# Four small operations between the scan runs: from the queue of GpSimd to that of VectorE

## The chip, the cores and the metric

The kernel runs as one program on all 8 cores of a Trainium2 chip; every core works on 4 of the 32 images and no core talks to another. The metric is the device time in microseconds (us) of the slowest core. The engines of a core are TensorE (PE, its weight loads PEld), VectorE (DVE), ScalarE (ACT), GpSimd (POOL) and SyncE (SP), which here only issues transfers. Each engine executes its own queue in order and waits on semaphores.

## The reference, cut to what matters

An image of 64 x 64 pixels with 64 channels is cut into 4 x 4 patches; an attention inside each patch gives 256 tokens h of 64 channels. Then `h = h + attn(layernorm(h))`, where `attn` is two selective scans one after the other (forward, then backward over the flipped and normed output of the first) plus a convolution with a GELU, and at last a mixture of 16 experts with the best two picked. The four operations that the change moves belong to the selective scan:

```
xi, z = split(x @ in_w.T + in_b);  xi = silu(xi)
proj  = xi @ xp_w.T + xp_b
dt    = softplus(proj[:, :128] + dt_b);  B = proj[:, 128:256];  C = proj[:, 256:]
for t in tokens:                       # state h: heads x 16 x 16
    h = h * exp(dt[t] * A) + dt[t] * xi[t] * B[t]
    y[t] = sum_n(h * C[t])
y = (y + xi * D_skip) * silu(z);  out = y @ out_w.T + out_b
```

## The kernel before, in words

The work of a core falls into the attention (about the first 88 us of the span), four scan runs, and the experts (from about 254 us). A **run** r is one direction for two of the four images: runs 0 and 1 are forward, runs 2 and 3 backward; run r + 2 starts from the output of run r. A tile of a run is 128 partitions by `WIDE` = 512 columns (two images by 256 tokens). The 128 x 16 state rows make 16 **pieces** of such a tile, worked on as `PAIRS` = 8 pairs (pair 7 is scanned as two single pieces).

For each pair k of a run the engines do this:

- SyncE lands dt, copied over 128 partitions, from a DRAM buffer (`land_dt`, L1443) into one of 8 landing slots.
- ScalarE forms the decay exp(dt * A) from it (`decay`, L1076).
- TensorE spreads dx = dt * xi over the partitions into PSUM (`spread_dx`, L814). It may overwrite a PSUM bank when the scan of four pieces ahead is done.
- DVE multiplies by B (`inject`, L1234) and scans along the tokens (`scan`, L1242).
- GpSimd multiplies the states by C (`times_c`, L1182), in `PIECES` order, each after its scan.
- TensorE sums the states into y (`sum_states`, L833) for pieces 0 to 3, 4 to 7, 8 to 11 in this run and for the last four at the start of the next run, behind the first spreads of dx.

Beside this, the next run is prepared. Where each step stands is written by hand in the tables `PE_AT`, `ACT_AT`, `DVE_AT` and `POOL_AT`: a step with the number k is put behind pair k in that engine's queue (behind piece group k on GpSimd). The order for run r + 1, while run r is scanned, is this:

- y of run r - 1 is gated on DVE (`gated`, L1250, behind pair 0), projected on TensorE (`project_out`, L844), squared on ScalarE (`square`, L1004, behind decay pair 3), averaged on TensorE (L785), turned into 1/sigma on ScalarE (`inverse_root`, L1010 and L1012), and DVE scales the new x (`scale`, L1224, behind pair 1).
- TensorE projects x to xi and z (L795), ScalarE applies SiLU (L1020, L1028), TensorE projects xi (L803), ScalarE does the softplus as relu(v) + ln(1 + exp(-|v|)) (`softplus`, L1037 to L1045; the logarithm L1045 comes last), behind decay pair 3 in run 0 and pair 4 in runs 1 and 2.
- The **chain of dt and dx** is made by `tower_chain`: the sum of the two parts of the softplus gives dt (`add_dt`, L974), its product with xi gives dx (`times_xi`, L981), ScalarE rounds dx to bf16 (`part_high`, L1059), the remainder is taken (`part_rest`, L985), rounded by ScalarE (`part_middle`, L1063), and the low part is taken (`part_low`, L989). For run 0 DVE does the four operations ahead of the scans, for runs 1 to 3 GpSimd does them.
- SyncE saves dt to DRAM (L1432), lands pair 0 of it, stacks the three parts of dx for TensorE (`stack_dx`, L1452), waits for their arrival, and only then issues the landings of pairs 1 to 7:

```
    for r in range(4):
        save_dt(r)
        land_dt(r, 0)
        stack_dx(r)
        sp.wait_ge(S("dx_rows"), 48 * (r + 1))
        for i in range(1, PAIRS):
            land_dt(r, i)
```

The four operations all read and write tiles of the arena in SBUF; injection and scan have one of their inputs in PSUM (`dx_bank`). In run 3 GpSimd also splits the experts' weights (L1187), and DVE works out the routing (L1299 to L1343) between its pairs.

Of the kernel before, what the change touches and what calls it, by code (L numbers as in the profile page):

```python
# [59 lines left out]
    {"square": 4, "root": 4},  # L60
]
DVE_AT = [
    {},
    {"gated": 0, "scale": 1},
    {"gated": 0, "scale": 1},
    {"gated": 0, "add": 1, "scale": 2, "logits": 3, "second": 4, "tokens": 4, "weights": 5, "parts": 5},
]
POOL_AT = [
    {"dt": 2, "rest": 3, "low": 4},
    {"dt": 2, "rest": 3, "low": 4, "conv": 6},  # L70
    {"dt": 2, "rest": 3, "low": 4},
    {"low_weights": (0, 1, 2, 3)},
]

# [80 lines left out]
def attention_and_tower(core, xin, params, bsel, rsel, weights, out):  # L155
# [50 lines left out]
    with nc.Block() as block:  # L206
# [17 lines left out]
        def _(pool):  # L224
# [32 lines left out]

            schedule(step)
            tower_gpsimd(pool, core, t, tower_sem)

        @block.scalar
# [496 lines left out]
def wide(view, n, w):  # L758

    at = n * WIDE % view.shape[-1]  # L760
    return view[:, at:at + w * WIDE]


def by_seq(view):
    return view.rearrange("p (s t) -> p s t", t=T)
# [203 lines left out]
def tower_chain(engine, t, S):  # L969

    def add_dt(r):
        engine.wait_ge(S("dt_ln"), r + 1)
        engine.wait_ge(S("dt_relu"), r + 1)
        engine.tensor_tensor(t.dt, t.dt, t.soft, ALU.add).then_inc(S("dt"), 1)  # L974

    def times_xi(r):
        engine.wait_ge(S("dt"), r + 1)
        engine.wait_ge(S("xi"), r + 1)
        if r >= 1:
            engine.wait_ge(S("dx_part"), 3 * r)  # L980
        engine.tensor_tensor(t.dx, t.dt, t.xi[r % 2], ALU.mult).then_inc(S("dx"), 1)  # L981

    def part_rest(r):
        engine.wait_ge(S("dx_part"), 3 * r + 1)
        engine.tensor_tensor(t.rest, t.dx, t.parts[0], ALU.subtract).then_inc(S("dx_rest"), 1)  # L985

    def part_low(r):
        engine.wait_ge(S("dx_part"), 3 * r + 2)
        engine.tensor_tensor(t.parts[2], t.rest, t.parts[1], ALU.subtract).then_inc(S("dx_part"), 1)  # L989

    return add_dt, times_xi, part_rest, part_low
# [179 lines left out]

def tower_gpsimd(pool, core, t, S):

    add_dt, times_xi, part_rest, part_low = tower_chain(pool, t, S)

    def times_c(r, k, w):
        n = SP * r + k
        pool.wait_ge(S("scan"), n + w)
        if k == 0:
            pool.wait_ge(S("c_out"), r + 1)  # L1180
        part = wide(t.state, n, w).rearrange("p (k c) -> p k c", c=WIDE)
        pool.tensor_tensor(part, part, t.cm[r % 2].unsqueeze(1).to_broadcast([128, w, WIDE]), ALU.mult).then_inc(S("ch"), w)  # L1182

    def low_weights(i, n):
        cols = slice(i * 2 * EXPERTS * HID // n, (i + 1) * 2 * EXPERTS * HID // n)
        pool.wait_ge(S("w_split"), 1)
        pool.tensor_tensor(t.w_low[:, cols], core.w_raw[:, cols], t.w_high[:, cols], ALU.subtract).then_inc(S("w_split"), 1)  # L1187

    def add_conv():
        pool.wait_ge(S("conv_gelu"), 1)  # L1190
        pool.tensor_tensor(core.h[:, :], core.h[:, :], t.conv, ALU.add).then_inc(S("conv_added"), 1)

    pool.wait_ge(core.sem("h_out"), 1)
    pool.memset(by_seq(t.decay)[:, :, 0:1], 0.0).then_inc(S("starts"), 1)
    for r in range(4):
        at = POOL_AT[r]
        for i, (k, w) in enumerate(PIECES):
            times_c(r, k, w)
            if i == at.get("dt"):
                add_dt(r + 1)  # L1200
                times_xi(r + 1)
            if i == at.get("rest"):
                part_rest(r + 1)
            if i == at.get("low"):
                part_low(r + 1)
            if i == at.get("conv"):
                add_conv()
            if i in at.get("low_weights", ()):
                low_weights(i, len(at["low_weights"]))


def tower_vector(dve, core, t, S):

    add_dt, times_xi, part_rest, part_low = tower_chain(dve, t, S)
    p, x, h = core.p, core.x[:, :], core.h[:, :]

    def scale(i):

        dve.wait_ge(S("rstd"), i + 1)
        j = i % 2  # L1220
        out, bias = half(x, j), 0.0
        if i in (2, 3):
            out, bias = half(x, j)[:, ::-1], core.cols[:, 5:6]
        dve.scalar_tensor_tensor(out, t.norm_banks(i)[0], bias, t.rstd[i % 2], ALU.add, ALU.mult)\  # L1224
           .then_inc(S("x_ready"), 1)

    def inject(r, i):

        n = SP * r + 2 * i
        if i == 0:  # L1230
            dve.wait_ge(S("b_out"), r + 1)
        dve.wait_ge(S("dx_mm"), n + 2)
        pair = wide(t.dx_bank, n, 2).rearrange("p (k c) -> p k c", c=WIDE)
        dve.tensor_tensor(pair, pair, t.bm[r % 2].unsqueeze(1).to_broadcast([128, 2, WIDE]), ALU.mult).then_inc(S("inject"), 2)  # L1234

    def scan(r, k, w):
        n = SP * r + k
        dve.wait_ge(S("decay"), n + w)
        dve.wait_ge(S("inject"), n + w)
        if n >= STATES and n % 4 == 0:  # L1240
            dve.wait_ge(S("y_mm"), (n - STATES) // 4 + 1)
        dve.tensor_tensor_scan(wide(t.state, n, w), wide(t.decay, n, w), wide(t.dx_bank, n, w), 0.0, ALU.mult, ALU.add)\  # L1242
           .then_inc(S("scan"), w)

    def gated(r):
        dve.wait_ge(S("y_mm"), 4 * r + 4)
        dve.wait_ge(S("z"), r + 1)
        if r >= 1:
            dve.wait_ge(S("centred" if r < 3 else "o_mm"), 2 + r if r < 3 else 1)
        dve.tensor_tensor(t.gate, t.y_bank[r % 2], t.zs[r % 2], ALU.mult).then_inc(S("gated"), 1)  # L1250

    def convolve():

        dve.wait_ge(S("x_ready"), 2)
        dve.tensor_scalar(t.conv, x, p("conv_w", 1, 1), None, ALU.mult).then_inc(S("conv"), 1)
        dve.wait_ge(S("conv"), 1)
        after, before = by_seq(t.conv)[:, :, 1:T], by_seq(t.conv)[:, :, 0:T - 1]
        dve.scalar_tensor_tensor(after, by_seq(x)[:, :, 0:T - 1], p("conv_w", 0, 1), after, ALU.mult, ALU.add)\
           .then_inc(S("conv"), 1)
        dve.wait_ge(S("conv"), 2)  # L1260
        dve.scalar_tensor_tensor(before, by_seq(x)[:, :, 1:T], p("conv_w", 2, 1), before, ALU.mult, ALU.add)\
           .then_inc(S("conv"), 1)
# [101 lines left out]
    def rest():  # L1364
        add_dt(0)
        times_xi(0)
        part_rest(0)
        part_low(0)
        scale(1)
        convolve()  # L1370
        for r in range(4):
            at = DVE_AT[r]
            for k in range(PAIRS):
                inject(r, k)
                for piece, w in PIECES:
                    if piece // 2 == k:
                        scan(r, piece, w)
                if k == at.get("gated"):
                    gated(r - 1)
                if k == at.get("add"):  # L1380
                    add_backward(2)
                if k == at.get("scale"):
                    scale(r + 1)
                if k == at.get("logits"):
                    logits(0)
                    pick_top(t.top, t.first)
                if k == at.get("second"):
                    pick_second(0)
                if k == at.get("tokens"):
                    tokens_low(0)  # L1390
                if k == at.get("weights"):
                    weigh(0)
                if k == at.get("parts"):
                    split_dispatch(0)
        for e in range(EXPERTS):
            if e == DVE_LAST["gated"]:
                gated(3)
            if e == DVE_LAST["add"]:
                add_backward(3)
            if e == DVE_LAST["scale"]:  # L1400
                scale(5)
            if e == DVE_LAST["logits"]:
                logits(1)
                pick_top(t.top, t.first)
            if e == DVE_LAST["second"]:
                pick_second(1)
            if e == DVE_LAST["tokens"]:
                tokens_low(1)
            if e == DVE_LAST["weights"]:
                weigh(1)  # L1410
            if e == DVE_LAST["parts"]:
                split_dispatch(1)
            if e > 0:
                weigh_hidden(e - 1)
            gate_hidden(e)
        for e in range(EXPERTS):
            weigh_hidden(EXPERTS + e - 1)
            gate_hidden(EXPERTS + e)
            if e == 2:
                add_experts(0)  # L1420
        weigh_hidden(2 * EXPERTS - 1)
        add_experts(1)
# [153 lines left out]
```

## Time and profile before

| what | value |
|---|---|
| time, 3 runs | 332.34, 332.5 (median), 332.78 us |
| time of the profiled execution | 330.1 us |
| span of its slowest core (core 7) | 328.3 us |
| spans of all cores | 323.1 to 328.3 us |
| DVE busy | 240.2 us (73%) |
| TensorE busy | 214.1 us (65%) |
| ScalarE busy | 148.9 us (45%) |
| GpSimd busy | 120.0 us (37%) |
| mean granted TensorE clock, core 7 | 0.793 |

The span runs from the first to the last instruction of the slowest core; the time of the execution also holds what lies around it. Busy shares are means over three stages with different limits. In rows of the timeline the columns are start, duration (of the whole group where xN stands at the end), engine, line, operation, what is written from what, and in brackets the idle time of the engine before it with what ended it. All times inside the trace are microseconds from the start of core 7's span.

### The profile page before, as it was taken

Reading aid. Unit: us, or ns where it says so; the run is one execution under the profiler, and the core shown is the slowest. Engines: PE = TensorE matmul, PEld = TensorE weight load, DVE = VectorE, ACT = ScalarE, POOL = GpSimd, SP = SyncE. Lnnn points to the kernel's source line nnn. Section 1 sums busy time; section 2 is a strip of 40 time slices with the busy share of each in tenths; the row PEclk is TensorE's granted clock in tenths of the full one; section 3 lists DMA queues with packets and bytes.
Section 4 is the critical chain, followed back from the end, with each engine's and each line's share of the span. In section 5 each row is a group of like instructions: output and inputs, shape, how many; then the busy total and the mean of one; then the engine's idle time right before and its main releaser. Section 6 shows DMA issues by size and latency. Waiting matters only on the chain.

```text
span 328.3 us, 2677 instructions; the slowest of 8 cores (323.1 to 328.3 us)
## 1 busy us (share of the span) xinstructions
PE 214.1 (65%) x836; PEld 73.8 (22%) x836; DVE 240.2 (73%) x267; ACT 148.9 (45%) x220; POOL 120.0 (37%) x68
## 2 busy tenths in 40 slices
PE   0199996963684465558636674455034799899993
PEld 0162342320232111004101230012000133233331
DVE  0644639799853599895995699697999657997773
ACT  2412783226382197835951687155202137452330
POOL 0027022032300258953598529979523500000000
PEclk9999999975787559565955598569555699999998
DMA  7999100000006865299046924495000000000000
GB/s 169 278 365 328 59 0 0 1 0 1 2 32 112 189 194 155 52 236 212 29 111 148 240 66 112 114 237 131 0 0 0 0 0 3 0 0 18 0 0 18
DMA packets 9342, 29.66 MB, mean 90 GB/s; under 512 B 1040, under 2 KB 3056, under 8 KB 8944
## 3 DMA queue, kind: packets, MB, share of 16 engines
q1 hardware_dynamic: 9328, 29.49, 34.4%
q8 instruction: 6, 0.10, 0.1%
q14 instruction: 8, 0.07, 0.1%
HBM read 26.60 MB, written 1.31 MB: 85 GB/s over the span
## 4 chain that ended last, share of the span: by engine, by line
PE 34%; DVE 24%; DMA 14%; ACT 13%; issue 8%; POOL 4%; SPq 1%; DVEq 0%; ACTq 0%; POOLq 0%
DMA arena<-dt_rows 8%; PE psum L596 6%; DVE arena L1242 5%; PE psum L892 4%; PE psum L876 4%; PE psum L877 4%; ACT arena L1076 3%; DMA arena<-in_xin 3%; DVE psum L1234 3%; DMA arena<-arena 3%; PE psum L884 3%; PE psum L544 2%; DVE arena L455 2%; POOL arena L1182 1%; DVE arena L1306 1%
## 5 line engine op out<-in xcount | busy, mean ns | idle before, releaser
L1182 POOL TENSOR_TENSOR arena<-arena 128x1024 f32<-128x1024 f32 (+1 forms) x36 | 75.6, 2110 | 65.1 <-DVE arena L1242 59.7
L1242 DVE TENSOR_TENSOR_SCAN arena<-arena,psum 128x1024 f32<-128x1024 f32 (+1 forms) x36 | 73.3, 2047 | 8.0 <-ACT arena L1076 3.3
L1076 ACT ACTIVATE arena<-arena,neg_a 128x510 f32<-128x510 f32 x64 | 42.0, 710 | 42.6 <-DMA arena<-dt_rows 40.9
L814 PE MATMUL psum<-arena,rsel 96*128 96x512 bf16 x64 | 27.4, 536 | 38.0 <-DVE arena L1242 34.3
L1234 DVE TENSOR_TENSOR psum<-psum,arena 128x1024 f32<-128x1024 f32 x32 | 38.9, 1215 | 11.6 <-PE psum L814 11.6
L833 PE MATMUL psum<-arena,pack 128*32 128x512 f32 x128 | 26.3, 908 | 24.0 <-POOL arena L1182 24.0
L1107 ACT ACTIVATE arena<-psum 128x512 f32<-128x512 f32 x32 | 18.8, 597 | 37.7 <-PE psum L877 37.6
L1350 DVE TENSOR_TENSOR arena<-psum,arena 128x512 f32<-128x512 f32 x32 | 22.0, 688 | 10.6 <-ACT arena L1107 9.1
L876 PE MATMUL psum<-arena 128*128 128x512 f16 x64 | 25.0, 390 | 5.1 <-DVE arena L1242 5.1
L877 PE MATMUL psum<-arena 128*128 128x512 f16 x64 | 24.8, 387 | 0.0
L1355 DVE TENSOR_TENSOR arena<-psum,arena 128x512 f32<-128x512 f32 x32 | 22.1, 690 | 2.4
L892 PE MATMUL psum<-arena,w 128*64 128x256 f32 x128 | 20.7, 404 | 0.5 <-DVE arena L1355 0.5
L814 PEld LDWEIGHTS psum<-arena,rsel 96*128 96x128 bf16 x64 | 5.2, 112 | 66.7 <-DVE arena L1242 49.3
L596 PE MATMUL psum<-arena,wv_folded 128*128 128x512 f32 x32 | 16.8, 663 | 1.2 <-ACT arena L304 0.7
L596 PE MATMUL psum<-arena,wk_folded 128*128 128x512 f32 x32 | 15.7, 629 | 2.5 <-DVE arena L430 2.5
L304 ACT ACTIVATE arena<-psum 128x1024 f32<-128x1024 f32 x8 | 8.2, 1023 | 16.0 <-PE psum L596 16.0
L803 PE MATMUL psum<-arena,pack 128*128 128x512 f32 x24 | 14.2, 703 | 1.6 <-ACT arena L1020 1.6
L247 POOL TENSOR_TENSOR arena<-arena 128x1024 f32<-128x1024 f32 x2 | 4.7, 2355 | 27.4 <-ACT arena L325 27.4
L884 PE MATMUL psum<-arena,sel 64*128 64x256 f16 x64 | 12.7, 279 | 1.4 <-DVE arena L1355 1.4
L447 DVE TENSOR_TENSOR arena<-psum,arena 128x1024 f32<-128x1024 f32 x8 | 9.6, 1212 | 4.0 <-PE psum L596 4.0
L231 POOL TENSOR_TENSOR arena<-arena 128x2048 f32<-128x2048 f32 x1 | 4.5, 4545 | 21.8 <-DMA arena<-in_xin 21.8
L795 PE MATMUL psum<-x_norm,pack 128*128 128x256 f32 x32 | 10.2, 470 | 3.5 <-DVE x_norm L1224 3.5
(172 smaller groups left out, 327.1 us busy)
## 6 DMA issues: line engine op xcount, KB each, us to landing
arena<-dt_rows SPq DMA_DIRECT2D x32, 512.0 KB, 7.5
arena<-in_xin SPq DMA_DIRECT2D x8, 512.0 KB, 11.8
w_raw<-in_wmoe SPq DMA_DIRECT2D x1, 2048.0 KB, 23.5
arena<-arena SPq DMA_DIRECT2D x12, 128.0 KB, 4.5
pack<-in_params SPq DMA_DIRECT2D x1, 1178.0 KB, 16.6
sel<-in_ffn SPq DMA_DIRECT2D x1, 1056.0 KB, 24.9
dt_rows<-arena SPq DMA_DIRECT2D x4, 256.0 KB, 2.0
w<-in_w SPq DMA_DIRECT2D x1, 512.0 KB, 26.5
```

What stands on the lines that cost most here:

```text
L596: mm = pe.matmul(dst[:, b * BANK:(b + 1) * BANK], weights, source[:, b * BANK:(b + 1) * BANK], start=True, stop=True)
L814: pe.matmul(wide(t.dx_bank, n, 1), core.rsel[:, 128 * j:128 * j + 128], t.rows[r % 2][0:96, m * WIDE:(m + 1) * WIDE], start=True, stop=Tru ...
L833: mm = pe.matmul(t.y_bank[r % 2][32 * m:32 * m + 32, :], p("ysel", 32 * j, 32), wide(t.state, 4 * quad + m, 1), start=False, stop=(j == 3))
L876: pe.matmul(bank[n % 2], t.w_high[:, at:at + HID], t.tokens[j], start=True, stop=False)
L877: pe.matmul(bank[n % 2], t.w_low[:, at:at + HID], t.tokens[j], start=False, stop=True).then_inc(S(name), 1)
L884: mm = pe.matmul(t.d_bank[n % 2][:, q * T:(q + 1) * T], core.sel[0:64, at:at + 128], t.dispatch[j][0:64, :], start=True, stop=True)
L892: mm = pe.matmul(t.y_bank[j][64 * q:64 * q + 64, 0:T], core.w3[:, 64 * e:64 * e + 64], t.hidden[n % HIDDENS][:, q * T:(q + 1) * T], start= ...
L1076: act.activation(by_seq(wide(t.decay, n, 1))[:, :, 1:T], by_seq(wide(t.landing, n, 1))[:, :, 1:T], ACT.Exp, scale=core.neg_a[:, at:at + 1] ...
L1182: pool.tensor_tensor(part, part, t.cm[r % 2].unsqueeze(1).to_broadcast([128, w, WIDE]), ALU.mult).then_inc(S("ch"), w)
L1234: dve.tensor_tensor(pair, pair, t.bm[r % 2].unsqueeze(1).to_broadcast([128, 2, WIDE]), ALU.mult).then_inc(S("inject"), 2)
L1242: dve.tensor_tensor_scan(wide(t.state, n, w), wide(t.decay, n, w), wide(t.dx_bank, n, w), 0.0, ALU.mult, ALU.add)\
L1355: dve.tensor_tensor(t.hidden[n % HIDDENS], t.d_bank[n % 2], t.hidden[n % HIDDENS], ALU.mult).then_inc(S("hidden"), 1)
```

## The change

The sum, the product, the remainder and the low part for runs 1 to 3 leave GpSimd's queue, where they stood behind the products of piece groups 2, 2, 3 and 4, and stand in DVE's queue behind the scans of pairs 3, 3, 4 and 5. The instructions themselves, their operands and their semaphores are the same.

```
 DVE_AT = [
-    {},
-    {"gated": 0, "scale": 1},
-    {"gated": 0, "scale": 1},
+    {"dt": 3, "rest": 4, "low": 5},
+    {"gated": 0, "scale": 1, "dt": 3, "rest": 4, "low": 5},
+    {"gated": 0, "scale": 1, "dt": 3, "rest": 4, "low": 5},
...
 POOL_AT = [
-    {"dt": 2, "rest": 3, "low": 4},
-    {"dt": 2, "rest": 3, "low": 4, "conv": 6},
-    {"dt": 2, "rest": 3, "low": 4},
+    {},
+    {"conv": 6},
+    {},
...
 def tower_gpsimd(pool, core, t, S):
-    add_dt, times_xi, part_rest, part_low = tower_chain(pool, t, S)
...
             times_c(r, k, w)
-            if i == at.get("dt"):
-                add_dt(r + 1)
-                times_xi(r + 1)
-            if i == at.get("rest"):
-                part_rest(r + 1)
-            if i == at.get("low"):
-                part_low(r + 1)
...
                 if k == at.get("gated"):
                     gated(r - 1)
+                if k == at.get("dt"):
+                    add_dt(r + 1)
+                    times_xi(r + 1)
+                if k == at.get("rest"):
+                    part_rest(r + 1)
+                if k == at.get("low"):
+                    part_low(r + 1)
                 if k == at.get("add"):
                     add_backward(2)
```

## Rows read from the trace of the kernel before

**Rows 1.** The page's first line.

```profile
span 328.3 us, 2677 instructions; the slowest of 8 cores (323.1 to 328.3 us)
```

**Rows 2.** Groups of instructions, shapes apart: line, operation, count, busy us, mean ns.

```profile
L974 DVE TENSOR_TENSOR arena<-arena 128x512 f32<-128x512 f32 x1 | 0.7, 693 | 1.2 <-ACT arena L1045 1.2
...
L1312 DVE TENSOR_TENSOR arena<-arena 128x64 f32<-128x64 f32 x4 | 0.9, 225 | 0.1
```

**Rows 3.** Who waited for whom, 114 to 232 us: total us, times, longest.

```profile
DVE x_norm L1224 <- ACT arena L1012: 7.8, 3, 3.9
...
DVE psum L1234 <- PE psum L814: 6.0, 3, 3.0
```

**Rows 4.** Timeline of run 0, pairs 3 to 7.

```profile
122.25 2.29 DVE L1242 TENSOR_TENSOR_SCAN arena<-arena,psum 128x1024 f32<-128x1024 f32 x1 [0.51 <-ACT arena L1076]
...
123.86 0.63 ACT L1045 ACTIVATE arena<-arena 128x512 f32<-128x512 f32 x1
...
124.45 1.21 DVE L1234 TENSOR_TENSOR psum<-psum,arena 128x1024 f32<-128x1024 f32 x1
...
129.34 2.29 DVE L1242 TENSOR_TENSOR_SCAN arena<-arena,psum 128x1024 f32<-128x1024 f32 x1
...
132.89 1.15 POOL L989 TENSOR_TENSOR arena<-arena 128x512 bf16<-128x512 f32 x1
...
139.44 1.23 DVE L1234 TENSOR_TENSOR psum<-psum,arena 128x1024 f32<-128x1024 f32 x1 [0.71 <-PE psum L814]
```

**Rows 5.** Timeline, from run 0 to run 1, up to the scaling.

```profile
136.85 12.46 SPq L1443 DMA_DIRECT2D arena<-dt_rows  x7
...
144.18 0.81 PE L844 MATMUL psum<-arena,wo_centred 128*64 128x256 f32 x4
...
147.44 1.33 ACT L1076 ACTIVATE arena<-arena,neg_a 128x510 f32<-128x510 f32 x2 [0.92 <-DMA arena<-dt_rows]
...
148.68 0.45 ACT L1004 ACTIVATE arena<-psum,cols 128x256 f32<-128x256 f32 x1
...
151.31 0.48 DVE L1224 SCALAR_TENSOR_TENSOR x_norm<-psum,cols,arena 128x256 f32<-128x256 f32 x1 [3.90 <-ACT arena L1012]
```

**Rows 6.** Timeline of run 1, pairs 3 to 5, and the next boundary.

```profile
156.68 2.29 DVE L1242 TENSOR_TENSOR_SCAN arena<-arena,psum 128x1024 f32<-128x1024 f32 x1
...
160.72 0.63 ACT L1045 ACTIVATE arena<-arena 128x512 f32<-128x512 f32 x1
...
163.84 2.29 DVE L1242 TENSOR_TENSOR_SCAN arena<-arena,psum 128x1024 f32<-128x1024 f32 x1
...
169.73 1.16 POOL L989 TENSOR_TENSOR arena<-arena 128x512 bf16<-128x512 f32 x1
...
176.29 1.23 DVE L1234 TENSOR_TENSOR psum<-psum,arena 128x1024 f32<-128x1024 f32 x1 [3.00 <-PE psum L814]
...
187.81 0.48 DVE L1224 SCALAR_TENSOR_TENSOR x_norm<-psum,cols,arena 128x256 f32<-128x256 f32 x1 [2.34 <-ACT arena L1012]
```

**Rows 7.** Timeline of run 2, pair 3, and the first injection of run 3.

```profile
193.17 2.29 DVE L1242 TENSOR_TENSOR_SCAN arena<-arena,psum 128x1024 f32<-128x1024 f32 x1
...
196.49 0.63 ACT L1045 ACTIVATE arena<-arena 128x512 f32<-128x512 f32 x1
...
212.05 1.23 DVE L1234 TENSOR_TENSOR psum<-psum,arena 128x1024 f32<-128x1024 f32 x1 [2.26 <-PE psum L814]
```

**Rows 8.** Timeline of run 3: DVE's routing beside GpSimd's products.

```profile
229.57 2.34 POOL L1182 TENSOR_TENSOR arena<-arena 128x1024 f32<-128x1024 f32 x1 [0.43 <-DVE arena L1242]
...
229.83 2.16 DVE L1306 TENSOR_TENSOR arena<-arena 128x64 f32<-128x64 f32 x1
...
232.03 2.04 DVE L1308 TENSOR_TENSOR arena<-arena,pack 128x64 f32<-128x64 f32 x1
...
238.13 0.20 DVE L1316 SCALAR_TENSOR_TENSOR arena<-arena 128x64 f32<-128x64 f32 x1
...
238.36 2.35 POOL L1182 TENSOR_TENSOR arena<-arena 128x1024 f32<-128x1024 f32 x1 [4.37 <-DVE arena L1242]
```

## The prediction, made before the changed kernel had run

> **What bounds the kernel now.** I began with the page: the profiled execution spans 328.3 us [rows 1]. Its shares of busy time say little here, because the change touches only the stretch of the four scan runs, so I read the waits of that stretch next, and then its timeline in order. VectorE (DVE) stands still in two places only: 7.8 us in all before the scaling of a new x, waiting for ScalarE, and 6.0 us before the first injection of a run, waiting for TensorE's L814 [rows 3]. Everywhere else in that stretch DVE works back to back: injection 1.21 us, scan 2.29 us, one pair every 3.55 us, each instruction starting about 0.08 us before the one ahead ends (124.45 against 122.25 + 2.29 = 124.54) [rows 4]. So DVE's stream sets the time, plus two waits per run boundary. The question is what feeds these waits.
>
> The second is fed through a long loop. The low part of dx for run 1 is done on GpSimd (POOL) at 132.89 + 1.15 = 134.04 [rows 4]. 2.81 us later, at 136.85, SyncE issues the seven further landings of dt, which stand behind the arrival of dx's rows in its queue; they come one after the other, ScalarE's decay of pair 3 waits for the last it needs until 147.44, and only behind it in ScalarE's order come the square (148.68) and the root, so that the scaling starts at 151.31 after 3.90 us of idle DVE [rows 5]. In run 1 the same (low part ends 170.88). The scaling moves with the end of the low part as long as DVE and TensorE reach it earlier than that, which leaves 3.90 us of room at the first boundary and 2.34 us at the second [rows 5, 6]. TensorE's room is the way from run 0's output projection (it starts at 144.18) to the square at 148.68. From the scaling hangs the next projection, and from that the logarithm (L1045) that the sum of dt needs.
>
> **The change, part by part.** Removed from POOL: per run four operations, of which the low part's takes 1.15 us [rows 4]. POOL's products of pairs 3 and 4 come earlier; nobody on DVE waits for them except through TensorE at the end of a run, where 0.71, 3.00 and 2.26 us of waiting stand [rows 4, 6, 7]. Those 6.0 us are all that can be won there, and DVE uses them up itself: it gains four operations per run at 0.69 us [rows 2]; the wait of the product for the sum costs 0.04 us (as 232.03 after 229.83 + 2.16 [rows 8]), and each hand-over to the next queued instruction gives 0.08 us back. That is 1.34 us for sum and product, 0.61 us for the remainder, 0.61 us for the low part: 2.56 us per run. SyncE's queue keeps its order; its save of dt and its landings follow the sum and the low part wherever these end.
>
> The move adds a wait: on DVE the sum stands behind scan pair 3 and waits for the logarithm. Queued behind it are injection and scan of pairs 4 to 7, and with them everything. The logarithm ends at 124.49 in run 0, when the scan ends at 124.54: no wait [rows 4]. In run 1 it ends at 161.35, the scan at 158.97: 2.38 us of new idle time [rows 6]. In run 2 it ends at 197.12, the scan at 195.46: 1.66 us [rows 7]. On POOL the same wait cost DVE nothing.
>
> There is a second new cost. These operations have both inputs in SBUF. Where DVE ran such an operation beside a POOL product, it did not finish before the product: L1306 took 2.16 us instead of the 0.22 us of its shape and ended at 231.99, 0.08 us after POOL's at 231.91; the next one, L1308, was held again by POOL's next instruction (2.04 us) [rows 2, 8]. Injection and scan, with one input in PSUM, keep 1.21 and 2.29 us beside POOL [rows 4, 6]. From the same rows a held operation ends at POOL's end plus its own time less 0.15 us, thus + 0.54 us for one of 0.69. A product of POOL starts 0.14 us after the scan it reads, and an operation queued directly behind a scan comes ahead of it: L1316 at 238.13 took 0.20 us, POOL began at 238.36 [rows 8]. So remainder and low part go free, as they stand directly behind scans 4 and 5. The product with xi does not: it starts 0.04 us after the sum ends, and POOL's product of pair 3 has been due since 124.68. No row shows POOL held by DVE, so I bound this: nothing (2.17 us less), or POOL at the sum's end, 125.22. I take the second; the rows nearest to it are L1306 and L1308, where POOL got in ahead of a dependent chain twice. The Trainium skill, page "SBUF — State Buffer", section "Who interferes with whom", says that a VectorE instruction with two SBUF inputs and a GpSimd instruction that reads SBUF exclude each other for a whole instruction, whichever starts first. By it the product starts at 125.22 and the sum of the whole change is the 5.3 us below; if only DVE were ever held, POOL would start at 124.68 and the total be about 4.8 us. The trace shows the one direction and is silent on the other.
>
> Run 0: sum 124.53 to 125.22, POOL's product to 125.22 + 2.35 = 127.57, product with xi to 128.11, injection of pair 4 at 128.03 instead of 124.45, + 3.58. With the remainder + 4.19, scan 5 ends at 131.63 + 4.19 = 135.82, the low part at 135.74 + 0.69 = 136.43 against 134.04: + 2.39. Scans end at 138.73 + 4.80 = 143.53. The first injection of run 1 moves from 139.44 to 143.45, + 4.0. With that, DVE reaches the scaling at 151.31 - 3.90 + 4.0 = 151.4, and the output projection starts at 148.2, still ahead of the square; the landings put the scaling at 151.31 + 2.39 = 153.7. The boundary swallows the rest and leaves + 2.39.
>
> Run 1: logarithm 163.74, sum and product from 163.78 (POOL's product of pair 3 runs 161.50 to 163.85 and no longer holds them), injection of pair 4 at 165.12 instead of 158.89, + 6.23; with the remainder + 6.84; low part ends at 166.13 + 6.84 - 0.08 + 0.69 = 173.58 against 170.88, + 2.70. Next scaling + 2.70. Scans end at 176.29 - 3.00 + 7.45 = 180.74, so the first injection of run 2 is at 180.66, + 4.37; DVE is at the scaling at 187.81 - 2.34 + 4.37 = 189.8, and the scaling comes at 190.5: the wait swallows the difference again.
>
> Run 2: logarithm 199.82; POOL's product of pair 3 runs 198.30 to 200.65, holds the sum to 201.19; product with xi to 201.92; injection of pair 4 + 6.46. Then 0.61 + 0.61: + 7.68 at the end of the scans, which was 212.05 - 2.26 = 209.79 and becomes 217.5. The first injection of run 3 starts then, 5.3 us after 212.05. Run 3 waits once more before its scaling (7.8 - 3.90 - 2.34 = 1.5 us), but that wait begins with DVE's own adding of run 2's output, so it moves along and swallows nothing; the experts behind it are a chain too. **Sum: + 5.3 us**, on the profiled execution 330.1 to 335.4. The runs shown have a median of 332.5, 2.4 us above the profiled one; I carry the difference over: 337.8 us.
>
> **The rivals.**
> 1. *The port does not matter.* With no holding anywhere the same working gives + 0.23, + 0.53 at the scalings and + 2.5 us at the end: 335.0 us. With the holding only of run 2's sum, the product in run 0 going free because DVE's two operations are 0.04 us apart, 0.64 us more: + 3.2 us, 335.7 us. For it: no row shows POOL held by DVE. Against: rows 8 for the principle.
> 2. *POOL gets in ahead of the remainder or the low part.* A held one costs 2.35 - 0.15 + 0.08 = 2.3 us, and one ahead of the low part moves the landings too. Held once in the three runs: + 7.6 us, 340.1 us. Against: L1316; for: the lead is only 0.2 us.
> 3. *Faster: the landings leave earlier.* POOL now does remainder and low part late, behind products of 2.35 us, and on DVE they stand directly behind scans 4 and 5. If the sum had not to wait for the logarithm, run 1's low part would end at 166.13 + 1.34 + 0.61 - 0.08 + 0.69 = 168.7 instead of 170.9, scaling, projection and logarithm of run 2 would come 2.0 us earlier, and at the first injection of run 3 it would be - 1.9 + 2.56 - 2.26 = - 1.6 us: 330.9 us. It decides where the logarithm ends less than some 0.7 us after scan 3, and nothing is held in run 0; the rows have 2.38 and 1.66 us. The logarithm would have to come faster from the scaling than in the trace; between runs 1 and 2 that way differs by 0.7 us (161.35 - 151.31 = 10.0, and 9.3), too little.
> 4. *No change:* the 13.8 us of waits take all of it. That needs the low part not to move, and the new wait at the end of run 2, the last, to be met by its 2.26 us alone: 2.56 + 1.66 is more.
>
> **From these to the numbers.** A change of this kernel under 0.2% (0.7 us) can't be told from none. Forecast + 5.3 us (with its variant at 4.8): 0.52. Rival 1: 0.25. Rival 2: 0.12. Rival 3: 0.06. Rival 4: 0.05. The range of the likeliest case alone is 336.8 to 338.8 (0.7 us for the speed of the way to the logarithm). The overall range leaves out rivals 3 and 4 and the repeated form of 2: 334.6 to 340.2 us. Faster 0.06, same 0.05, slower 0.89.
>
> **What the profile after would show.** Right: DVE idle before L974 in runs 1 and 2 (some 2.4 and 1.7 us), released by ScalarE L1045; L981 of run 0 at some 2.9 us instead of 0.69, L974 of run 2 at about 1.3; no idle time of DVE before L1234 at the run boundaries; the scalings still waiting, 2 to 2.5 us each at the first two boundaries; L985 and L989 at 0.69. The low part ends 2 to 3 us later in each run. Wrong: every one of the twelve operations at 0.69 (rival 1), an L985 or L989 above 2 us (rival 2), the first landings of runs 2 and 3 issued earlier than before (rival 3). The prediction fails if the scaling no longer hangs on the landings, or if TensorE's way to the logarithm changes its speed by a microsecond or more.

## The result and the profile after

| kernel | median us | runs | ratio to before, 95% interval |
|---|---|---|---|
| before | 332.42 | 332.21 to 332.78 (4) | |
| changed | 337.42 | 336.73 to 338.78 (4) | 1.0154, 1.0116 to 1.0192 |

The changed kernel is slower by 5.0 us (1.5%); forecast were + 5.3 us and 337.8 us. (A ratio is formed from the runs in the faster of the chip's two states alone, and need not equal the quotient of the medians.) Its page, beside [rows 1]: the span grew, the same 2677 instructions are executed, DVE has 12 more of them (279 against 267) and GpSimd 12 fewer (56 against 68).

```profile
span 334.9 us, 2677 instructions; the slowest of 8 cores (327.7 to 334.9 us)
...
PE 219.2 (65%) x836; PEld 73.5 (22%) x836; DVE 253.9 (76%) x279; ACT 149.0 (44%) x220; POOL 108.5 (32%) x56
```

DVE's busy time grew by 13.7 us, yet twelve operations of 0.69 us are 8.3 us. The groups of the page's core (core 5), with shapes apart, say where part of the rest is: L981 has a mean of 1202 ns, L974 one of 863, because one of their four executions each is long (2.73 and 1.37 us) while the other three take 0.69: 2.7 us in all. Another 3.7 us stand in L416, in the attention, ahead of everything that the change touches: it takes 6.4 us here and 2.7 on the page's core before, but 5.3 to 6.7 on the seven other cores before.

```profile
L981 DVE TENSOR_TENSOR arena<-arena 128x512 f32<-128x512 f32 x4 | 4.8, 1202 | 0.1
L974 DVE TENSOR_TENSOR arena<-arena 128x512 f32<-128x512 f32 x4 | 3.5, 863 | 5.4 <-ACT arena L1045 5.4
```

The slowest core is another one than before, and the cores start run 0 at different times. Core 7 of the changed kernel reaches scan pair 3 of run 0 within 0.1 us of core 7 before (122.19 against 122.25), so from here on its rows are read against [rows 3 to 7]. (In the changed kernel the injection is L1225, the scan L1233, GpSimd's product L1180, the scaling L1215.) Its waits of DVE, from 105 to 245 us, as total, times and longest:

```profile
DVE arena L974 <- ACT arena L1045: 5.2, 2, 3.3
DVE psum L1225 <- PE psum L814: 4.7, 1, 4.7
DVE x_norm L1215 <- ACT arena L1012: 3.3, 3, 1.5
```

Beside [rows 3] the scaling's waits have gone from 7.8 to 3.3 us, the 6.0 us before the first injections of runs 1 to 3 are gone (the 4.7 us that stand here belong to run 0's own first injection), and 5.2 us of waiting for the logarithm are new. Timeline of run 0, against [rows 4]:

```profile
122.19 2.29 DVE L1233 TENSOR_TENSOR_SCAN arena<-arena,psum 128x1024 f32<-128x1024 f32 x1 [0.79 <-ACT arena L1076]
124.47 0.69 DVE L974 TENSOR_TENSOR arena<-arena 128x512 f32<-128x512 f32 x1
124.62 2.75 POOL L1180 TENSOR_TENSOR arena<-arena 128x1024 f32<-128x1024 f32 x1 [1.85 <-DVE arena L1233]
125.19 2.73 DVE L981 TENSOR_TENSOR arena<-arena 128x512 f32<-128x512 f32 x1
127.85 1.22 DVE L1225 TENSOR_TENSOR psum<-psum,arena 128x1024 f32<-128x1024 f32 x1
...
131.40 0.67 DVE L985 TENSOR_TENSOR arena<-arena 128x512 f32<-128x512 f32 x1
...
131.63 2.67 POOL L1180 TENSOR_TENSOR arena<-arena 128x1024 f32<-128x1024 f32 x1 [4.25 <-DVE arena L1233]
...
135.54 0.67 DVE L989 TENSOR_TENSOR arena<-arena 128x512 bf16<-128x512 f32 x1
...
143.25 1.21 DVE L1225 TENSOR_TENSOR psum<-psum,arena 128x1024 f32<-128x1024 f32 x1
```

This is the held operation, and both directions of it. The sum runs alone from 124.47 to 125.16. GpSimd's product of pair 3 is due at 124.62 and is recorded for 2.75 us instead of 2.35: it stood until the sum was done. The product with xi comes 0.03 us behind the sum, finds GpSimd in between, and needs 2.73 us; it ends 0.55 us after GpSimd. All eight cores show 2.72 or 2.73 us here. The remainder and the low part, directly behind their scans, come first and take 0.67 us; now GpSimd is the one held, 2.67 us instead of 2.35. The first boundary, against [rows 5], and the two chains that follow, against [rows 6, 7]:

```profile
139.04 12.06 SPq L1441 DMA_DIRECT2D arena<-dt_rows  x7
...
149.23 1.33 ACT L1076 ACTIVATE arena<-arena,neg_a 128x510 f32<-128x510 f32 x2 [0.81 <-DMA arena<-dt_rows]
150.47 0.45 ACT L1004 ACTIVATE arena<-psum,cols 128x256 f32<-128x256 f32 x1
150.97 0.70 PE L785 MATMUL psum<-arena,pack 128*128 128x256 f32 x2 [1.90 <-ACT arena L1004]
152.57 0.48 DVE L1215 SCALAR_TENSOR_TENSOR x_norm<-psum,cols,arena 128x256 f32<-128x256 f32 x1 [1.48 <-ACT arena L1012]
...
160.37 2.35 POOL L1180 TENSOR_TENSOR arena<-arena 128x1024 f32<-128x1024 f32 x1 [1.18 <-DVE arena L1233]
161.46 0.63 ACT L1045 ACTIVATE arena<-arena 128x512 f32<-128x512 f32 x1
...
162.12 1.16 DVE L974 TENSOR_TENSOR arena<-arena 128x512 f32<-128x512 f32 x1 [1.89 <-ACT arena L1045]
...
188.85 0.48 DVE L1215 SCALAR_TENSOR_TENSOR x_norm<-psum,cols,arena 128x256 f32<-128x256 f32 x1 [0.40 <-ACT arena L1012]
...
199.11 0.63 ACT L1045 ACTIVATE arena<-arena 128x512 f32<-128x512 f32 x1
199.78 0.69 DVE L974 TENSOR_TENSOR arena<-arena 128x512 f32<-128x512 f32 x1 [3.27 <-ACT arena L1045]
...
216.66 1.21 DVE L1225 TENSOR_TENSOR psum<-psum,arena 128x1024 f32<-128x1024 f32 x1
```

The landings are issued 2.2 us later than before (139.04 against 136.85), the scaling comes 1.3 us later, the next one 1.0 us later; and the first injection of run 3 stands 4.6 us later, without a wait.

### The profile page after: what moved, and what is told of

It is laid out like the page before. It is cut to its first block, busy times and chain, and to the rows that moved or that the text cites. A ratio compares the mean times of both kernels' runs of the same rounds, so it can differ in the third digit from the quotient of the medians.

```text
span 334.9 us, 2677 instructions; the slowest of 8 cores (327.7 to 334.9 us)
## 1 busy us (share of the span) xinstructions
PE 219.2 (65%) x836; PEld 73.5 (22%) x836; DVE 253.9 (76%) x279; ACT 149.0 (44%) x220; POOL 108.5 (32%) x56
## 4 chain that ended last, share of the span: by engine, by line
PE 32%; DVE 29%; DMA 13%; ACT 13%; issue 9%; SPq 1%; POOL 1%; DVEq 0%; ACTq 0%; POOLq 0%
DMA arena<-dt_rows 8%; DVE arena L1233 6%; PE psum L596 5%; PE psum L892 5%; PE psum L876 5%; PE psum L877 4%; DVE psum L1225 4%; ACT arena L1076 3%; DMA arena<-in_xin 3%; PE psum L884 3%; DMA arena<-arena 3%; DVE arena L416 2%; DVE arena L455 2%; PE psum L544 2%; DVE arena L1297 1%
## 5 line engine op out<-in xcount | busy, mean ns | idle before, releaser
L1180 POOL TENSOR_TENSOR arena<-arena 128x1024 f32<-128x1024 f32 (+1 forms) x36 | 78.0, 2171 | 88.1 <-DVE arena L1233 82.2
L1233 DVE TENSOR_TENSOR_SCAN arena<-arena,psum 128x1024 f32<-128x1024 f32 (+1 forms) x36 | 73.4, 2047 | 8.1 <-ACT arena L1076 3.4
L814 PE MATMUL psum<-arena,rsel 96*128 96x512 bf16 x64 | 29.3, 548 | 54.5 <-DVE arena L1233 51.8
L1225 DVE TENSOR_TENSOR psum<-psum,arena 128x1024 f32<-128x1024 f32 x32 | 39.0, 1218 | 4.6 <-PE psum L814 4.6
L833 PE MATMUL psum<-arena,pack 128*32 128x512 f32 x128 | 28.3, 975 | 10.4 <-POOL arena L1180 10.4
L814 PEld LDWEIGHTS psum<-arena,rsel 96*128 96x128 bf16 x64 | 4.8, 106 | 87.5 <-DVE arena L1233 77.3
L596 PE MATMUL psum<-arena,wk_folded 128*128 128x512 f32 x32 | 16.9, 671 | 3.6 <-DVE arena L430 3.6
L795 PE MATMUL psum<-x_norm,pack 128*128 128x256 f32 x32 | 10.4, 478 | 3.5 <-DVE x_norm L1215 3.5
L552 PE MATMUL psum<-arena,pack 128*128 128x128 f32 x6 | 1.6, 448 | 16.1 <-DVE arena L377 16.1
```

Of the source, the lines that this page charges most:

```text
L596: mm = pe.matmul(dst[:, b * BANK:(b + 1) * BANK], weights, source[:, b * BANK:(b + 1) * BANK], start=True, stop=True)
L814: pe.matmul(wide(t.dx_bank, n, 1), core.rsel[:, 128 * j:128 * j + 128], t.rows[r % 2][0:96, m * WIDE:(m + 1) * WIDE], start=True, stop=Tru ...
L833: mm = pe.matmul(t.y_bank[r % 2][32 * m:32 * m + 32, :], p("ysel", 32 * j, 32), wide(t.state, 4 * quad + m, 1), start=False, stop=(j == 3))
```

## The experiments

All ratios are to the kernel before on the same chip; its median was 332.1 us in the first group of four, 332.3 in the second and 332.5 in the last three.

| what | median us | ratio, 95% interval |
|---|---|---|
| changed, GpSimd's product waits for dx | 334.75 | 1.0086, 1.0059 to 1.0113 |
| only the chain in run 0 on DVE | 334.67 | 1.0046, 1.0010 to 1.0083 |
| changed, softplus earlier | 336.65 | 1.0116, 1.0060 to 1.0173 |
| only sum and product on DVE | 334.11 | 1.0044, 1.0012 to 1.0075 |
| before, square and root earlier | 329.11 | 0.9886, 0.9826 to 0.9945 |
| changed, square and root earlier | 335.38 | 1.0109, 1.0072 to 1.0146 |
| changed, chain one pair later | 341.08 | 1.0239, 1.0171 to 1.0307 |
| only remainder and low part on DVE | 334.94 | 1.0068, 1.0035 to 1.0101 |
| changed, product waits and softplus earlier | 334.73 | 1.0062, 1.0035 to 1.0088 |
| changed, all three | 332.19 | 0.9995, 0.9973 to 1.0017 |
| before, square, root and softplus earlier | 328.27 | 0.9870, 0.9827 to 0.9912 |

**GpSimd out of the way.** In `tower_gpsimd`:

```
         for i, (k, w) in enumerate(PIECES):
+            if k == 6 and r < 3:
+                pool.wait_ge(S("dx"), r + 2)
             times_c(r, k, w)
```

> The changed kernel, but in runs 0 to 2 GpSimd's product of pair 3 also waits until the product with xi is done, so it can't be in the port then. Holding theory: L981 of run 0 falls from 2.73 to 0.69 us, L974 never exceeds 0.69, the low part of run 0 comes about 2.0 us earlier, the scaling behind it 1.3 to 2.0 us earlier, and this is carried to the end: 335.4 to 336.1 us against 337.4. Rival (only DVE's own work and the wait for the logarithm cost, a held operation is swallowed by the wait before the scaling): 337.4 us, unchanged.

334.75 us, the holding theory's side and 0.65 us below its range. In the trace L981 takes 0.69 us on every core and no L974 is longer. Timeline of its slowest core:

```profile
125.19 0.69 DVE L974 TENSOR_TENSOR arena<-arena 128x512 f32<-128x512 f32 x1
125.92 0.69 DVE L981 TENSOR_TENSOR arena<-arena 128x512 f32<-128x512 f32 x1
126.74 2.35 POOL L1180 TENSOR_TENSOR arena<-arena 128x1024 f32<-128x1024 f32 x1 [3.59 <-DVE arena L981]
```

A wait added on the other engine makes the kernel faster by 0.7% of the time before. By the ratios 2.3 us of the 5.0 are the holding, by the medians 2.3 as well (+ 5.0 against + 2.7); the two intervals together leave some 0.7 to 3.8 us.

**Only run 0.** `DVE_AT[0]` keeps the chain, the tables of runs 1 and 2 go back to those of before.

> Only the chain for run 1 (worked on in run 0) is on DVE; the chains for runs 2 and 3 stay on GpSimd. No wait for the logarithm exists in run 0, so this prices DVE's 2.56 us plus the held product. Theory (what is left is the shift of the first scaling, through the landings of dt, and nothing later swallows it): scaling 1.3 to 2.4 us later, 333.7 to 334.8 us. Rival A (the 3.9 us of waiting before the scaling swallow all): 332.4 us. Rival B (all of DVE's new time is added, 4.7 us): 337 us.

The median is + 2.6 us, the ratio gives 1.5 us with an interval from 0.3 to 2.8, which fits the theory's 1.3 to 2.4. Rival B (+ 4.7) is excluded; rival A (no change) lies just outside the interval. The first boundary swallows part of the held product and of DVE's 2.56 us, and not all.

**Softplus earlier.**

```
-    {"square": 3, "root": 3, "silu": 3, "softplus": 4, "parts": 6},
+    {"square": 3, "root": 3, "silu": 3, "softplus": 3, "parts": 6},
```

(for runs 1 and 2)

> The changed kernel with ScalarE's softplus of runs 1 and 2 placed ahead of the decay of pair 4 instead of behind it. Theory (DVE waits in order for the logarithm): the logarithm ends 0.7 to 1.3 us earlier in each of the two runs, DVE's wait before L974 shrinks by as much, and the gain of run 1 reaches the next scaling through the low part: 335.0 to 336.2 us. Rival (the decay of pair 4 becomes late, and scan 4 waits for it): 337.4 us, unchanged.

336.65 us: less than the theory's gain, and its interval (1.0060 to 1.0173) also holds the 1.0154 of the changed kernel. The waits say why:

```profile
L974 DVE TENSOR_TENSOR arena<-arena x4: 691/1029/1367, 95.9 to 200.4; 128x512 f32<-128x512 f32 x4
...
  ACT arena L1045: 4.2, 3
```

From the scaling to the end of the logarithm it now takes, averaged over the cores, 9.3 us in run 1 and 9.4 in run 2, after 9.7 and 10.5 in the changed kernel. But the logarithm now ends while GpSimd's product of pair 3 runs, on all eight cores in run 1 and on seven in run 2, and a held L974 takes up to 1.37 us. In the changed kernel this was so on six cores in run 1 and on one in run 2. So the mean L974 grows from 1.08 to 1.36 us in run 1 and from 0.77 to 1.23 in run 2: the holding takes back most of the first gain and nearly half of the second.

**Only sum and product, only remainder and low part.** The other two operations go back to GpSimd, behind the same products as before.

> Only the sum and the product with xi are on DVE; remainder and low part stay on GpSimd behind its products of pairs 3 and 4. Theory: the wait for the logarithm and the held product stay, but DVE carries 1.22 us less per run, and GpSimd's low part comes about 1 us earlier than DVE's behind scan 5: + 2.0 to + 2.8 us on before, 334.4 to 335.2 us. Rival (remainder and low part cost nothing on DVE, since they stand directly behind scans and bring the landings forward): 337.4 us or more.

> Only remainder and low part are on DVE (behind scans 4 and 5); sum and product stay on GpSimd. Theory: ScalarE's high part ends at 128.0, 164.9 and 200.7, where GpSimd's product of pair 3 runs, so the remainder waits and is held in all three runs and DVE loses 2.0, 4.9 and 4.2 us, of which the waits at the boundaries swallow the first two: + 1.5 to + 2.6 us on before, 333.9 to 335.0 us. Rival (their 1.22 us per run are hidden in the waits of 6.0 us before the first injections): 332.4 us.

334.11 and 334.94 us, the first just under its range by the theory, the second in it. Each half alone costs 0.4% and 0.7%, together 1.1%; the whole change costs 1.5%, which the intervals can't tell from that sum. For the second half the mechanism is another wait than for the first. Timeline of its slowest core, run 1:

```profile
165.49 5.12 POOL L1182 TENSOR_TENSOR arena<-arena 128x1024 f32<-128x1024 f32 x2
165.77 0.62 ACT L1059 ACTIVATE arena<-arena 128x512 bf16<-128x512 f32 x1
166.41 1.97 DVE L985 TENSOR_TENSOR arena<-arena 128x512 f32<-128x512 f32 x1 [2.46 <-ACT arena L1059]
```

DVE waits 2.46 us for ScalarE's high part and is then held by GpSimd's product. The remainder takes 1.96 to 1.99 us on all cores in all three runs.

**Square and root earlier, before and changed.**

```
-    {"square": 3, "root": 3, "silu": 3, "softplus": 4, "parts": 6},
+    {"square": 2, "root": 2, "silu": 3, "softplus": 4, "parts": 6},
```

> The kernel before, with ScalarE's square and root of runs 1 and 2 placed behind the decay of pair 2 instead of pair 3. Theory (the scaling hangs on the landing of pair 3 only by ScalarE's order): the scaling comes 2.1 us earlier at the first boundary, DVE's wait before it shrinks from 3.9 to under 2 us, and 1.5 to 1.8 us more at the second: 328.3 to 330.5 us against 332.4. Rival (the landings reach the scans anyway, scan of pair 2 or 3 waits for its decay instead): 332.4 us.

> The changed kernel with the same move of square and root. Theory (here DVE reaches the scaling only 1.5 and 0.4 us before it comes, as it has used up the rest of the wait itself): the gain is at most what is left of these waits, 1.3 to 2 us: 335.4 to 336.1 us, so the change costs more (6 to 7 us) once the boundary wait no longer swallows it. Rival (the landings set the boundary in both kernels alike): the same gain as in the kernel before, about 333.5 us.

329.11 and 335.38 us, both with the theory, the second at the lower edge of its range. On the kernel before it is a gain of 1.1%, which beats both kernels. Boundary of its slowest core (core 6), from the decay of pair 2 on, against [rows 5]:

```profile
145.78 1.33 ACT L1076 ACTIVATE arena<-arena,neg_a 128x510 f32<-128x510 f32 x2 [1.00 <-DMA arena<-dt_rows]
147.02 0.45 ACT L1004 ACTIVATE arena<-psum,cols 128x256 f32<-128x256 f32 x1
148.78 0.38 ACT L1010 ACTIVATE arena<-psum 128x256 f32<-128x256 f32 x1 [1.31 <-PE psum L785]
149.19 0.42 ACT L1012 ACTIVATE arena<-arena 128x256 f32<-128x256 f32 x1
149.52 1.31 ACT L1076 ACTIVATE arena<-arena,neg_a 128x510 f32<-128x510 f32 x2
149.64 0.48 DVE L1224 SCALAR_TENSOR_TENSOR x_norm<-psum,cols,arena 128x256 f32<-128x256 f32 x1 [2.17 <-ACT arena L1012]
```

The square follows the decay of pair 2 at once, and nobody misses the later decay of pair 3. In the changed kernel the same move leaves the square waiting for the output projection instead, because DVE brings the gated y later:

```profile
151.03 1.12 PE L844 MATMUL psum<-arena,wo_centred 128*64 128x256 f32 x4
152.21 0.47 ACT L1004 ACTIVATE arena<-psum,cols 128x256 f32<-128x256 f32 x1 [0.94 <-PE psum L844]
```

On seven of eight cores the square waits so at the first boundary (0.94 to 1.98 us), in the kernel before with the same move on one (0.17 us).

The distance between the two placements of the chain grows from 5.0 to 6.3 us by the medians and from 1.5% to 2.2% by the ratios. That part of the change's price had been hidden in the wait at the boundary fits these rows, but the times don't show it: the intervals, 0.4 and 0.7% to either side, also allow an equal distance.

**Chain one pair later.** In `DVE_AT[1]` and `[2]`, `"dt": 4, "rest": 5, "low": 6`.

> The changed kernel with the chain one pair later on DVE in runs 1 and 2 (behind scans 4, 4, 5, 6). The logarithm is done by then, so there is no wait for it. Theory (sum directly behind a scan comes ahead of GpSimd's product, but the product with xi is then held 2.73 us as in run 0, and the low part ends 3.4 us later, which moves the landings and the next scaling): slower, 338.5 to 340.5 us. Rival (the waits for the logarithm, 1.9 and 3.3 us, are the cost that counts): 333 to 335 us.

341.08 us, 3.7 above the changed kernel, on the theory's side and above its range by 0.6. Without any wait for the logarithm the kernel is slower still. But the wait was exchanged for a held product in both runs; no run has this later chain together with the waiting product of GpSimd, so the wait for the logarithm has no price of its own here. Run 1 of its slowest core:

```profile
165.98 0.67 DVE L974 TENSOR_TENSOR arena<-arena 128x512 f32<-128x512 f32 x1
166.21 2.65 POOL L1180 TENSOR_TENSOR arena<-arena 128x1024 f32<-128x1024 f32 x1 [1.25 <-DVE arena L1233]
166.68 2.73 DVE L981 TENSOR_TENSOR arena<-arena 128x512 f32<-128x512 f32 x1
...
177.10 0.67 DVE L989 TENSOR_TENSOR arena<-arena 128x512 bf16<-128x512 f32 x1
...
194.53 0.48 DVE L1215 SCALAR_TENSOR_TENSOR x_norm<-psum,cols,arena 128x256 f32<-128x256 f32 x1 [4.60 <-ACT arena L1012]
```

The product with xi is held as in run 0, the low part is late, and the scaling lets DVE wait 4.60 us for it.

**Combinations.**

> The changed kernel with both: GpSimd's product of pair 3 waits for the product with xi, and the softplus of runs 1 and 2 stands ahead of the decay of pair 4. With the softplus moved alone, the logarithm came earlier but fell inside GpSimd's product, and L974 took 1.36 us instead of 0.69. Theory (waiting for the logarithm and holding are two costs in series, and the second took back what the first gave): with the holding gone DVE's wait falls to about 1.7 us without an L974 over 0.69, 0.5 to 1.5 us below the kernel that has only the waiting product: 333.2 to 334.3 us. Rival (DVE's wait doesn't set the end any more): 334.7 us.

334.73 us is the rival's number and 0.4 us above the theory's range. The ratio is 1.0062, after 1.0086 for the waiting product alone, and the intervals overlap, so a small gain is neither shown nor excluded. In the trace the wait before L974 of run 1 falls to 1.7 to 1.9 us and no L974 is above 0.69, but that of run 2 stays near 3.1 us on four of eight cores, where the theory had 1.7.

> The changed kernel with all three: waiting product, earlier softplus, earlier square and root. Theory (what then stays of the change is DVE's 2.56 us per run and a wait for the logarithm that an in-order queue can't avoid): 331.2 to 333.2 us, still 2 us or more above the 329.1 us of the kernel before with the earlier square. Rival (with holding and late landings gone the operations are as well off on DVE): within 0.7 us of 329.1 us.

332.19 us, in the theory's range. The three repairs bring the change back to the time before, not below it, and the best version with the chain on DVE stays 3 us above the kernel before with only the square moved. A wait before L974 (1.7 to 3.1 us per run) and DVE's own work are what is left.

> The kernel before (chain on GpSimd) with the earlier square and root and the earlier softplus. Theory: on GpSimd the wait for the logarithm costs DVE nothing directly; GpSimd gets through its products up to 0.7 us earlier in each run, so TensorE's state sums ahead of the next run's first injection come earlier: 327.8 to 329.1 us. Rival (the decay of pair 4, now behind the softplus, makes scan 4 wait): 329.1 us or more, up to 331.

328.27 us, in the theory's range and the lowest time of all; whether it beats 329.11 the intervals don't tell. Its trace shows that the rival's wait is there too. DVE's waits on its slowest core, 110 to 245 us:

```profile
DVE arena L1242 <- ACT arena L1076: 8.5, 5, 2.8
DVE x_norm L1224 <- ACT arena L1012: 4.0, 3, 2.2
DVE psum L1234 <- PE psum L814: 2.0, 3, 0.7
```

Scan 4 of run 1 waits 1.84 to 2.24 us for its decay, and the first injections of runs 2 and 3 wait 0.6 us instead of 2.3 to 3.2: the wait moved forward within the run more than it went away.

This kernel and the one with all three repairs have the same two moves on ScalarE, and no operation of the chain is held in the latter (0.67 to 0.69 us on all cores). Between them stand 3.9 us (328.27 and 332.19; ratios 0.9870 and 0.9995). That is what the chain on DVE, with the wait added on GpSimd, still costs without the holding. Against the kernel before, with its longer waits at the boundaries, the waiting product alone had left 2.7 us.

## Why the prediction was right, and where its steps were off

The time was 0.4 us from the forecast and the sign and the mechanism were those of the forecast. The closeness of the sum is in part luck. On core 7 the first injection of run 3 moved by 4.6 us where 5.3 stood. Of its terms the shift of the second scaling was 1.0 us instead of 2.7, the wait for the logarithm in run 2 was 3.3 instead of 1.7, and the holding behind that wait was nothing instead of 0.6: the first two errors, 1.7 and 1.6 us, cancel. Moreover the prediction named as a sign of its failing that the way to the logarithm changes its speed by a microsecond or more, and in run 2 it did. Point by point, on core 7:

- **What bounds the kernel:** right in the main. "In two places only" was read too narrowly: in the same window DVE also waits 3.3 us for ScalarE's decay (2.76 at 114.78 and 0.51 at 122.25) and 1.21 us before L1250 at 181.22, for TensorE's sum of states (L833). The last one is still 1.04 us in the changed kernel. The scaling hangs on the landings by ScalarE's order. That had only been argued from the rows; moving the square alone shows it (329.11 us).
- **DVE's own work, 2.56 us per run:** right. Sum to next injection, without holding: 199.78 to 201.11 on core 7, 1.33 us, predicted 1.34.
- **The held product of run 0:** right. Predicted was 128.11 for its end, measured 125.19 + 2.73 = 127.92. The assumption that no row of before could show (GpSimd waits for DVE's sum, then DVE's product for GpSimd) is what the 2.75 us of GpSimd show, and the 2.73 us of L981 on all cores and the waiting product exclude rival 1.
- **Low part of run 0:** ends 136.21, + 2.2 us, predicted + 2.39.
- **"The landings put the scaling at 151.31 + 2.39":** the first mis-sized term. The seven landings were issued 2.2 us later but the decay of pair 3 started only 1.8 later (149.23 against 147.44), and TensorE's averaging L785 took 0.70 us instead of 1.22 (the granted clock around it was at its upper level, 1.00, after, and at its lower, 0.50, before). The scaling came + 1.3 us, and DVE waited 1.48 us for it where the prediction had 2 to 2.5. At the second boundary the low part was + 1.5 us (172.36 against 170.88) and the scaling + 1.0, where + 2.7 stood in the forecast, as it carried the first error on. DVE's wait there was only 0.40 us, and the output projection (185.03 + 1.12) ended 0.05 us before the square began: the landings still set the scaling, but with no room left.
- **Wait for the logarithm, 2.38 and 1.66 us:** the second mis-sized term. Run 1: 1.89 us, and the sum was held for another 0.47, together the predicted 2.4, with another split. Run 2: 3.27 us and no holding, where 1.66 and 0.6 stood; the held L974 that was expected there appears in run 1 instead, on six of eight cores. The logarithm came 2.6 us later than before (199.74 against 197.12), of which the scaling explains 1.0. The way from the scaling to it took 10.9 us instead of 9.3. Averaged over the cores it went from 9.5 to 10.5 us in run 2 and from 9.9 to 9.7 in run 1. The forecast allowed 0.7 us for it.
- **Boundaries without a wait before the first injection:** right for all three; + 4.6 us at the first injection of run 3 (5.3 predicted).
- **After run 3 nothing is swallowed:** right. The scaling of run 3 moved from 225.44 to 229.93 with nearly the same wait (1.43 after 1.53), and spans and medians moved by about as much.
- **Remainder and low part go free:** right, 0.67 us on all cores (rival 2 did not occur). They were free of holding, not free: they are nearly half of DVE's added work.
- **Rival 3, faster landings:** did not occur; the low part was late in each run (by 2.2, 1.5 and 2.9 us).

The longer way to the logarithm in run 2 has two visible parts. The first is TensorE's order. Ahead of the projection L795 stand a spread of dx (L814), which must wait until a scan of DVE has freed its bank, and L826. Before and after, on core 7, where the scaling is at 187.81 and 188.85:

```profile
186.70 1.06 PE L814 MATMUL psum<-arena,rsel 96*128 96x512 bf16 x2
```

```profile
188.51 1.03 PE L814 MATMUL psum<-arena,rsel 96*128 96x512 bf16 x2 [0.56 <-DVE arena L1233]
```

Before, DVE idled ahead of the scaling and its scan was done at 185.47; now the scan ends at 188.45, the spread waits for it, and L795 begins 2.19 us after the scaling instead of 1.28. In the changed kernel the spread waits so on seven of eight cores (0.20 to 1.20 us), before on none. The kernel with only the square moved, where the scaling comes earlier to the same scans, shows it too, on seven cores, and a way of 10.0 to 11.5 us, although it is faster.

The second part is L795 itself. Three columns of the windows from the scaling to the end of the logarithm are read here, TensorE's busy time, PEclk and the length of the window:

```profile
187.80:197.20 9.40, 7.52 (x27) 3.20 (x27) 8.86 (x7) 7.76 (x11) 2.54 (x3) 0.94 0.36 82
```

```profile
188.80:199.80 11.00, 10.33 (x30) 4.59 (x28) 7.34 (x6) 7.64 (x12) 6.85 (x3) 0.80 0.28 67
```

The granted clock was 0.94 of full speed before and 0.80 after, and L795's eight matmuls took 3.01 us instead of 1.89, with 0.63 over their own stretch instead of 1.00. The two parts, 0.9 and 1.1 us, don't settle every core: core 4 has the wait but no longer way, core 5 the longer way without the wait. No run here holds the clock fixed, so what sets it in this stretch isn't shown.

## What to carry to other kernels

An operation that is faster on the other engine can still cost time: count what it waits for in that engine's order, with everything queued behind it, and who else works at that moment. Where two engines can hold each other, put the operation directly behind the one that both wait for; the second of two dependent ones loses its place. Before moving work between engines, look at the waits at the stage boundaries and at the order in the engine that ends them last: here moving ScalarE's square and root by one pair was worth 1.1%, while no placement of the chain on DVE that was run gained anything.

## What the hardware showed that I had not expected

- The holding between DVE and GpSimd goes both ways: a GpSimd product of 2.35 us that became due 0.15 to 0.23 us into a DVE operation with two inputs in SBUF was recorded with 2.64 to 2.75 us, and a DVE operation of 0.69 us beside a running GpSimd product took up to 2.73 us. This is what the Trainium skill, page "SBUF — State Buffer", section "Who interferes with whom", states as an exclusive lock in which the first to start keeps the port for its whole instruction; the traces agree with it in both directions. The sum and the product of run 0 stood 0.03 to 0.04 us apart, and GpSimd got in between on every core.
- An added wait on GpSimd gave back nearly half of the change's cost (+ 1.5% to + 0.9%, each against its own runs of before).
